# VectorE takes over two PSUM copies per half in the attention, and the steps behind them move by two

**Trace summary.** One profiled execution on the slowest core, in us unless ns is written; L12 is line 12 of the kernel. 1 busy time (PEld: TensorE's weight loads), 2 busy tenths in 40 slices (PEclk: granted clock), 3 DMA queues, 4 the chain that ended last, 5 costly groups with the idle time before them and its releaser, 6 DMA issues. The chain is left out here.

```text
span 1926.5 us, 44033 instructions
## 1 busy us (share of the span) xinstructions
PE 1728.4 (90%) x17393; PEld 867.7 (45%) x17394; DVE 1463.1 (76%) x1565; ACT 1245.6 (65%) x1588; POOL 271.0 (14%) x298
## 2 busy tenths in 40 slices
PE   6896899999999999999999999642579999999995
PEld 3453233433433334333343343541456677667762
DVE  6666699899899998998999989467944554554556
ACT  2443799999999999999999999233522222222221
POOL 6000110001001000110101001000023323223220
PEclk9999899999999999999999999655579999999995
DMA  1221665565565656555556556490001111111117
GB/s 55 55 70 45 187 140 120 131 142 133 127 135 122 149 127 136 129 130 138 121 130 149 132 116 141 157 376 10 0 28 38 44 38 40 42 38 41 41 35 267
DMA packets 78717, 204.85 MB, mean 106 GB/s; under 512 B 10624, under 2 KB 48720, under 8 KB 64112
## 3 DMA queue, kind: packets, MB, share of 16 engines
q0 software_dynamic: 23232, 135.55, 30.9%
q1 hardware_dynamic: 55344, 67.26, 11.0%
HBM read 53.74 MB, written 25.56 MB: 41 GB/s over the span
## 5 line engine op out<-in xcount | busy, mean ns | idle before, releaser
L631 ACT ACTIVATE Pb<-ps 128x1024 f32<-128x1024 f32 x732 | 704.8, 1193 | 25.9 <-PE ps L502 23.5
L681 DVE TENSOR_TENSOR sums<-sums,Pb 128x2048 f32<-128x2048 f32 x276 | 632.5, 2292 | 50.7 <-ACT Pb L631 26.2
L502 PE MATMUL ps<-Q,K 98*32 98x512 f16 x8192 | 574.2, 382 | 25.6 <-PEq L124 17.6
L502 PEld LDWEIGHTS ps<-Q,K 98*32 98x32 f16 x8192 | 187.3, 95 | 517.0 <-issue 230.8
L516 PE MATMUL ps<-Pb,V 128*32 128x512 f32 x2928 | 379.3, 594 | 0.0
L631 ACT ACTIVATE late<-ps 128x1024 f32<-128x1024 f32 x292 | 292.2, 1195 | 11.0 <-PE ps L502 9.3
L1107 PE MATMUL ps<-WX,xt 128*128 x1704 | 272.7, 309 | 9.8 <-issue 7.6
L1162 ACT ACTIVATE hT<-ps 128x512 f16<-128x512 f32 (+1 forms) x142 | 61.9, 487 | 339.5 <-PE ps L1114 339.5
L681 DVE TENSOR_TENSOR sums<-sums,late 128x2048 f32<-128x2048 f32 x108 | 247.5, 2292 | 20.6 <-ACT late L631 11.0
L1190 DVE TENSOR_TENSOR hT<-ps,hT 128x512 f16<-128x512 f32 (+1 forms) x142 | 72.6, 553 | 191.5 <-ACT hT L1162 191.5
L1107 PEld LDWEIGHTS ps<-WX,xt 128*128 128x128 f16 x1704 | 147.3, 97 | 130.8 <-issue 29.9
(11 more groups left out here) (218 smaller groups left out, 1439.9 us busy)
## 6 DMA issues: line engine op xcount, KB each, us to landing
dsums<-Pb POOLq DMA_DIRECT2D x67, 1024.0 KB, 7.3
dsums<-late POOLq DMA_DIRECT2D x29, 1024.0 KB, 7.4
sums<-dsums POOLq DMA_DIRECT2D x15, 1024.0 KB, 7.5
WX<-in_w SPq DMA_DIRECT2D x16, 682.0 KB, 12.2
Y<-expert_out SPq DMA_DIRECT2D x16, 512.0 KB, 8.8
K<-kl SPq DMA_DIRECT2D x96, 64.0 KB, 2.0
Q<-q_dram SPq DMA_DIRECT2D x168, 32.0 KB, 1.9
W2X<-in_w SPq DMA_DIRECT2D x8, 640.0 KB
```

The costliest lines, as they stand in the source:

```text
L502: m = pe.matmul(ps[r * D:(r + 1) * D, score_banks(h) + b], K8[0:KR, f * HALF + j, t * P + r * D:t * P + (r + 1) * D], Q8[0:KR, f, j, :], s ...
L631: s.activation(Pb[i % NP][:, 2 * a:2 * a + 2], ps[:, at:at + 2], ACT.Exp).then_inc(expd, 1)
L681: v.tensor_tensor(sums[:, hf % 2], sums[:, hf % 2], Pb[i % NP], ALU.add).then_inc(v_sum, 1)
```

**Old kernel.**

| what | before |
|---|---|
| median time of 3 runs | 1929.62 us (1926.98 to 1929.95) |
| time of the profiled execution | 1928.38 us |
| span of the profile | 1926.5 us |
| TensorE (PE) busy, of the span | 1728.4 us, 90% |
| VectorE (DVE) busy | 1463.1 us, 76% |
| ScalarE (ACT) busy | 1245.6 us, 65% |
| busy from 300 to 500 us (of 200.00) | PE 198.76, DVE 185.98, ACT 192.72 |
| granted TensorE clock there | 1.00 |
| exponentials (L631) | 732 + 292, mean 1193 and 1195 ns |
| additions with one exponential (L681) | 276 + 108, mean 2292 ns |

**Computes.**

```python
q = _l2norm(q); k = _l2norm(k)
attn = jnp.einsum('bhsd,bhtd->bhst', q, k) * temperature[None]
attn = jax.nn.softmax(attn, axis=-1)
out = jnp.einsum('bhst,bhtd->bhsd', attn, v)
out = out.transpose(0, 2, 1, 3).reshape(b, c, h, w)
out = jnp.einsum('oc,bchw->bohw', w_proj, out)
...
x = x + _L0_conv_ref(_ln_c(x), L0_conv_w_qkv, L0_conv_w_proj, L0_conv_temperature)
```

**Patch.**

`take` and `take_dens` move from ScalarE's program to VectorE's, as `tensor_copy` in place of an activation with Copy. On VectorE they stand ahead of the additions of steps 1 and 10, the steps that they had on ScalarE. The denominators, the inversion, the turning, the normalising, the projection, the copies of its result and the statistics come two steps later each; `total` stays at step 8. The wait for the third part of the q dump also goes ahead of ScalarE's first `x1_copy`.

```diff
--- before.py
+++ after.py
@@ -374,9 +374,9 @@
     NP = 7
     SETS = 3
 
-    AT_TAKE, AT_TOTAL, AT_DENS, AT_DEN = 1, 8, 10, 11
-    AT_INVERT, AT_TURN, AT_NORM = 12, 15, 16
-    AT_PROJ, AT_X1, AT_STAT = (18, 20, 23, 25), (22, 27), 29
+    AT_TAKE, AT_TOTAL, AT_DENS, AT_DEN = 1, 8, 10, 13
+    AT_INVERT, AT_TURN, AT_NORM = 14, 17, 18
+    AT_PROJ, AT_X1, AT_STAT = (20, 22, 25, 27), (24, 29), 31
 
     DMA_TILES = (5, 9, 13, 17, 22, 26)
     ND = len(DMA_TILES)
@@ -588,22 +588,10 @@
 
             @block.scalar
             def _(s):
-                def take(hf):
-                    s.wait_ge(pv_done, (hf + 1) * NT)
-                    if hf:
-                        s.wait_ge(att_t, hf)
-                    else:
-                        s.wait_ge(dumped[2], 16)
-                    s.activation(att, ps[:, bank(hf % 2)], ACT.Copy).then_inc(att_copied, 1)
-
-                def take_dens(hf):
-                    s.wait_ge(totalled, hf + 1)
-                    if hf:
-                        s.wait_ge(den_ps, hf)
-                    s.activation(dens, ps[:, bank(hf % 2)], ACT.Copy).then_inc(dens_copied, 1)
-
                 def x1_copy(n, h):
                     s.wait_ge(proj_ps, TW * n + 2 * h + 2)
+                    if h == 0 and n == 0:
+                        s.wait_ge(dumped[2], 16)
                     if h == 0 and n:
 
                         s.wait_ge(x1_out, 16 * n)
@@ -629,19 +617,27 @@
                         s.wait_ge(scored, 2 * i + a + 1)
                         at = score_banks(2 * i + a)
                         s.activation(Pb[i % NP][:, 2 * a:2 * a + 2], ps[:, at:at + 2], ACT.Exp).then_inc(expd, 1)
-                    if hf and t == AT_TAKE:
-                        take(hf - 1)
-                    if hf and t == AT_DENS:
-                        take_dens(hf - 1)
                     if hf and hf % 2 == 0 and t in AT_X1:
                         x1_copy(hf // 2 - 1, AT_X1.index(t))
-                take(LAST)
-                take_dens(LAST)
                 x1_copy(NW - 1, 0)
                 x1_copy(NW - 1, 1)
 
             @block.vector
             def _(v):
+                def take(hf):
+                    v.wait_ge(pv_done, (hf + 1) * NT)
+                    if hf:
+                        v.wait_ge(att_t, hf)
+                    else:
+                        v.wait_ge(dumped[2], 16)
+                    v.tensor_copy(att, ps[:, bank(hf % 2)]).then_inc(att_copied, 1)
+
+                def take_dens(hf):
+                    v.wait_ge(totalled, hf + 1)
+                    if hf:
+                        v.wait_ge(den_ps, hf)
+                    v.tensor_copy(dens, ps[:, bank(hf % 2)]).then_inc(dens_copied, 1)
+
                 def invert(hf):
                     v.wait_ge(den_ps, hf + 1)
                     v.reciprocal(rden[:], ps[:, bank(hf % 2), 0:TW * HALF].rearrange("p (t j a) -> p t j a", t=TW, j=HALF)).then_inc(den_rec, 1)
@@ -663,6 +659,10 @@
 
                 for i in range(STEPS):
                     hf, t = divmod(i, NT)
+                    if hf and t == AT_TAKE:
+                        take(hf - 1)
+                    if hf and t == AT_DENS:
+                        take_dens(hf - 1)
                     if hf and t == AT_INVERT:
                         invert(hf - 1)
                     if hf and t == AT_NORM:
@@ -679,6 +679,8 @@
                     else:
                         v.wait_ge(v_sum, added(i) - 1)
                         v.tensor_tensor(sums[:, hf % 2], sums[:, hf % 2], Pb[i % NP], ALU.add).then_inc(v_sum, 1)
+                take(LAST)
+                take_dens(LAST)
                 invert(LAST)
                 normalise(LAST)
                 for t in range(NT):
```

**Effect.** Run time stayed within half a per cent, down by 0.37%.

The changed kernel takes 1923.45 us (median of 9 runs, 1920.4 to 1926.13) against 1930.92 us (median of 9, 1926.98 to 1935.65) for the kernel before on the same chip: ratio 0.9963, 95% interval 0.9951 to 0.9975, so 4.8 to 9.5 us less.

What follows compares the result with a forecast made beforehand. The prediction took ScalarE and TensorE to limit the attention in turns. Fifteen halves at 0.47 us give 7.1 us less, the second copy perhaps up to as much again, mostly lost to waiting: 1922.5 us, from 1911 to 1930.

Steps and rivals of the forecast that it cites:

- The price of a ScalarE copy: On ScalarE, each copy taken away was said to cost 0.47 us to the next start, not its 0.75 us.
- The copy at step 1: At step 1, where ScalarE sets the pace, moving this copy should take its 0.47 us off each half.
- The copy at step 10: Just behind the total, at TensorE's pace: most of this second 0.47 us saving should turn into a longer wait for scores.
- The two-step shift: The steps behind the total come two steps later, which was said to cover the later denominators; no size given.
- The room on VectorE: In each half, some 3.6 us beside 25 additions of 2.29 us and other work should hold copies of 1.1 us.
- The end of the attention: No separate term: TensorE was to get its inputs for the total no later, as that waits for the last sums anyway.
- the strongest way to the other side: VectorE lags where its work bunches and ScalarE, short of free buffers, waits: 0.7 us a half net, 1940 us; slower had 0.09.

**Why the prediction was right in its sum and wrong about the room.**

**The main cause of the gain.** The kernel got 7.5 us faster mainly because ScalarE no longer copies the value products at step 1 of a half (4 heads by 512 queries, 32 steps), where ScalarE itself sets the attention's pace. With this copy alone back on ScalarE a half took 59.97 us against 59.46 us, 0.5 us in each of fifteen halves, and the copy's cost on ScalarE, from its start to the next exponential's, is 0.48 us. The evidence is the length of the halves; that kernel's time, 1926.5 us against 1923.5 us, points the same way by 3.0 us only. Its halves and its end together make 5 us, since with the last of these copies on ScalarE the end is 2.5 us shorter; the other 2 us lie within the spread of its runs (1926.1 to 1931.6 us).

**The price of a ScalarE copy: right.** I took it from the distance of the starts, 0.47 us, and not from its duration of 0.75 us; the kernels with such a copy on ScalarE show 0.48 us. The Trainium skill, page Perfetto Trace Analysis, section Optimizing Scalar/DVE Operations, gives ScalarE an overhead of some 51 ns on a read from PSUM, and says that the profiled latency is longer because the write's acknowledgement overlaps the next instruction. With the 1.2 GHz that the Trainium skill, page Trainium Kernel Development and Optimization, section NeuronCore Architecture, states, an estimate from these figures, if ScalarE takes one element a cycle, is 0.478 us for 512 elements and 0.904 us for 1,024. The traces agree: starts are 0.48 us and 0.904 us apart, while the copies in the kernel before last 0.60 to 0.98 us.

**The copy at step 1 counts in full: right.** I predicted 0.47 us a half, and with this copy alone put back a half took 0.51 us more, or 0.48 us where it has a projection in it.

**The copy at step 10 mostly turns into waiting: right.** With the copy of the denominators alone back on ScalarE the half took 59.63 us, 0.17 us more and not 0.48. In that kernel ten exponentials with the copy among them take 9.84 us, and in the changed kernel the same ten without it take 9.84 us too. The cause is TensorE, which has the total (the sum of the added exponentials over the partitions) to do just before: with the total done twice, 0.86 us more work, a half took 0.87 us more and the kernel 1936.5 us. Busy shares don't tell these two places apart; the wait for scores behind the total does.

**The two-step shift only has to cover the later denominators: right.** In the changed kernel no product of TensorE waits for VectorE between 266 and 1200 us. The kernel before with the shift alone took 1930.92 us, ratio 1.000 (0.999 to 1.001), and a half became 0.07 us shorter, which I had not counted. Whether the copies could move without the shift was not tried.

**The room on VectorE: wrong, left too large by a factor of about three and a half.** I counted 25 additions at their duration of 2.29 us, found 3.6 us of room in a half, put copies of 1.1 us in it and came to 60.4 us of work in a half of 62.4 us, which leaves 2.0 us. In fact VectorE's waiting fell from 34.6 to 8.6 us in fifteen halves, from 2.3 to 0.6 us each. The term that failed is the price of the additions. One that waits for the one before it starts 2.39 us after it, and only the four or five in a half with another operation behind them take 2.21 us; together they take about 58.9 us and not 57.3 us. The copy was sized nearly right: it costs 0.60 us, where I took 0.57 us from a row of another instruction. The sum stood all the same because the change just fits: VectorE falls behind in a half without a projection, to 3.4 us behind the exponentials, and comes back to 1.8 us in the longer one with it.

With two more copies on VectorE the kernel took 1939.8 us, 16 us more than changed and slower than the kernel before. TensorE's weight loads then waited 16.2 us for VectorE's copy of the denominators and its normalised values, and its products 9.5 us. So the strongest way to the other side that I named, VectorE late, is there one small step further on. I put it as a lack of free buffers, but ScalarE waited only 1.1 us for VectorE's additions in that kernel; the delay reaches it through TensorE, which waits in its own order.

**The end of the attention: missed.** I left it out of the sum, since TensorE was to get its inputs for the total no later. That holds in fifteen halves and fails in the last. From the last exponential's end to the attention's end it is 23.8 us, 2.9 us more than before. In the last half the copy of the value products now stands behind VectorE's last addition, and TensorE, which needs the bank that this copy frees, can't meanwhile sum the part of the exponentials that the DMA added up. With both of the last half's copies alone back on ScalarE the time was 1920.66 us (median of 4) and that stretch 21.4 us; with only the copies of the denominators back on ScalarE it was 23.6 us, so it is the copy of the value products that counts.

**Why 1922.5 us lay so close to 1923.45 us.** The first copy gives 15 x 0.48 = 7.2 us, the second 15 x 0.17 = 2.6 us, the shift about 1 us, and the end takes 2.9 us: 7.9 us less, against 7.5 us measured and 9.0 us in the two traces. I took off 7.1 us for the first copy and nothing for the second or the shift. That the result lay so close is partly luck: the 3.6 us of gain that I left out and the 2.9 us of loss that I didn't see nearly cancel.

**What to carry to other kernels.**

Where two engines take turns at being the limit, price a saved instruction by its place: follow the starts at that step, and count it only if no wait for the other engine stands within a few instructions behind it. Take what an instruction costs its engine from the distance of the starts, on the engine that gives it away and on the one that gets it, waits on its own results included. Before moving work onto an engine, see what other engines wait for in its order, and treat the last round, which has no next round to hide in, by itself: here leaving the last half's copies where they were gives 1920.7 us against 1923.5 us.

**What the runs showed of the hardware.**

- A VectorE addition that waits for the semaphore of the one just before it starts 2.39 us after it (720.81 to 723.20), though both last 2.29 us; the copy, which does not wait for that addition, starts 2.21 us after it (723.20 to 725.41). In the kernel before, an addition without that wait behaves like the copy. Its rows, the second of them line 678:

```profile
518.76 2.29 DVE L681 TENSOR_TENSOR sums<-sums,late 128x2048 f32<-128x2048 f32 x1
520.97 2.29 DVE L678 TENSOR_TENSOR sums<-late,Pb 128x2048 f32<-128x2048 f32 x1
523.36 7.09 DVE L681 TENSOR_TENSOR sums<-sums,Pb 128x2048 f32<-128x2048 f32 x3
```

  Here 2.21 us stand against 2.39 us for the same operation of the same size, so the wait costs 0.18 us. Copies show the same. In the kernel with two more copies, the first two are each waited for by the next and take 1.45 us to the third's start (712.81 to 714.26), 0.72 us each; the third, which the addition behind it doesn't wait for, takes 0.61 us:

```profile
712.81 1.41 DVE L636 COPY late<-ps 128x512 f32<-128x512 f32 x2
714.26 0.69 DVE L638 COPY late<-ps 128x512 f32<-128x512 f32 x1
714.87 2.28 DVE L683 TENSOR_TENSOR sums<-Pb,late 128x2048 f32<-128x2048 f32 x1
```

  The Trainium skill, page VectorE: DVE Perf Modes, section The DRAIN you can't avoid, found for chained copies that a semaphore after each costs nothing extra; these rows differ, and the measurement decides. Between 20 and 21 of a half's 25 additions are waited for by the next, which at 0.18 us each is, as an estimate, 3.7 us of VectorE's time in a half. That the time would fall without these waits was not tried.
- At the end of the attention the granted clock fell with TensorE's idle time. Three stretches of the changed kernel show it; the columns are the stretch, its length, busy time (and count) of PE, PEld, DVE, ACT and POOL, the granted clock, the DMA share and GB/s.

```profile
1201.00:1205.00 4.00, 1.92 (x16) 0.38 (x16) 3.90 (x2) 1.01 (x2) 0.00 (x0) 1.00 0.01 2
1205.00:1210.00 5.00, 1.66 (x8) 0.40 (x12) 3.18 (x3) 0.00 (x0) 0.00 (x0) 0.67 0.01 3
1210.00:1215.00 5.00, 3.85 (x20) 1.98 (x12) 0.95 (x2) 0.00 (x0) 0.00 (x0) 0.50 0.00 0
```

  The clock is still at its full level, 2.4 GHz, up to 1205 us; after TensorE's 5.19 us without work it is at the lower one, 1.2 GHz, from 1210 us on (0.50), and both sums take 1.94 us, where with the last copies on ScalarE the first took 1.07 us. In that kernel the second sum took 1.68 us. In the kernel before the clock fell too, but later: it is at 1.00 from 1205 to 1210 us, 0.96 from 1210 to 1215 us and 0.50 from 1215 to 1220 us, so that both of its sums ran at about 1.06 us and the steps behind them at the lower clock. So part of the 2.9 us is a copy's wait; that another part is the clock is argued from these rows and was not tried by itself.
